# A two-layer cross-attention decoder: another order in the opening, the norm scale applied by token row, high parts read straight from PSUM

### What does this kernel compute?

```python
def _L0_xattn_ref(value, key, query, mask, ...):
    v = value.reshape(B, -1, HEADS, HEAD_DIM) @ wv
    k = key.reshape(B, -1, HEADS, HEAD_DIM) @ wk
    q = query.reshape(B, -1, HEADS, HEAD_DIM) @ wq
    scores = jnp.einsum('bqhd,bkhd->bhqk', q, k)
    scores = jnp.where(mask == 0, jnp.float32(-1e+20), scores)
    attn = jax.nn.softmax(scores / jnp.sqrt(jnp.float32(EMBED)), axis=-1)
    out = jnp.einsum('bhqk,bkhd->bqhd', attn, v).reshape(B, S, E)
    attention = out @ w_out + b_out
    x = layernorm(attention + query, g1, beta1)
    ff = jax.nn.relu(x @ w_ff1 + b_ff1) @ w_ff2 + b_ff2
    return layernorm(ff + x, g2, beta2)
...
    h = _layernorm(x, ln1_g, ln1_b)
    x = x + _mha(h, h, h, sa_wq, sa_bq, ..., tgt_mask)
    h = _layernorm(x, ln2_g, ln2_b)
    x = x + _mha(h, encoder_outputs, encoder_outputs, ca_wq, ca_bq, ..., None)
    h = _layernorm(x, ln3_g, ln3_b)
    ff = jax.nn.relu(h @ ff_w1 + ff_b1) @ ff_w2 + ff_b2
    return x + ff
...
    x = _L0_xattn_ref(ctx_1024, ctx_1024, x, mask0, ...)
    x = _L1_xattn_ref(x, ctx_1024, mask1, ...)
```

### Which lines change?

- The scale g of every norm is applied by VectorE by token row, in step lz: (y - mean) * g, ahead of the 1/sqrt; ln then multiplies by it. A new load rows3 brings g4, g3 and g2 to the places of b_res0, g0 and be0. ScalarE adds only the shift after the transposition, and writes the high part hT[:, s, 0] straight from PSUM; VectorE makes the low part from PSUM, the shift and the high part in one instruction for each half.
- Epsilon is added by VectorE in ls, no longer by GpSimd in lr; the residual of norm 0 takes one GpSimd addition a half, where it took a multiplication and an addition.
- Opening: a third of the loads of k_raw goes out on ScalarE's queue; ScalarE runs a one-element exponential before it waits; VectorE writes the rows of mask0 in a fixed place, and clears the second lane of k_raw after q0_w, not before; the second run of fillers has 3 matmuls, not 5.
- Costs, earliest times and the ranks of the scheduler are new, so all five engines' orders are. The load of mask1, with no earliest time before, has 32.9 us; x0 goes from 29.5 to 15.7, sides from 27 to none, ff1_00 from 21.9 to 4.6, ff2_1 from 171.5 to 93.6.

```diff
@@ -49,9 +49,11 @@
 ROWS = {"rows0": ["b_res0", "g0", "be0", "b_ff0"],
         "rows1": ["g1", "be1", "b_o1", "bv1"],
         "rows2": ["bv2", "b_o2", "b_ff1"],
-        "sides": ["g0", "g2", "g3", "g4", "be0", "be2", "be3", "be4"]}
-TOKEN_ROWS = ["rows0", "rows1", "rows2"]
+        "rows3": ["g4", "g3", "g2"],
+        "sides": ["be0", "be2", "be3", "be4"]}
+TOKEN_ROWS = ["rows0", "rows1", "rows2", "rows3"]
 RI = {n: i for i, n in enumerate(sum((ROWS[k] for k in TOKEN_ROWS), []))}
+RI["g4"], RI["g3"], RI["g2"] = RI["b_res0"], RI["g0"], RI["be0"]
 ROWS_OF = {n: k for k in TOKEN_ROWS for n in ROWS[k]}
...
@@ -72,12 +74,12 @@
 SIDES = (0, 2, 3, 4)
-WARM_US, WARM_SHARE, WARM_MOST, WARM_FIRST, WARM_NEXT = 0.22, 0.6, 40, 7, 5
+WARM_US, WARM_SHARE, WARM_MOST, WARM_FIRST, WARM_NEXT = 0.22, 0.6, 40, 7, 3
 COST = {
-    ("tensor", "qp"): 0.87, ("scalar", "qp"): 0.72, ("vector", "qp"): 0.66,
...
@@ -148,15 +150,14 @@
             p.add(A, ("split", n, 0, i), "split", [(G, ("load", n, 0))])
             p.add(G, ("split", n, 0, i), "split", [(A, ("split", n, 0, i))] + before)
     for n, kb in LOAD_KB.items():
-        first = ([(G, EARLIER[n])] if n in EARLIER else []) + ([(V, ("mk", 0, 0))] if n == "mask1" else [])
+        first = ([(G, EARLIER[n])] if n in EARLIER else []) + ([x for s in range(LANES) for x in ((G, ("rx", 0, s)), (V, ("lz", 0, s)), (G, ("be", 0, 0)))] if n == "rows3" else [])
         p.add(G, ("load", n, 0), "load", first, kb=kb, own=2 * COST[G, "load"] if n == "kraw1" else 0.0)
     dense(("fold", 0, 0), "fold", [(G, ("load", "w_out", 0))], [A])
-    p.add(V, ("m1", 0, 0), "m1", [(G, ("load", "mask1", 0)), (V, ("mk", 0, 0))])
+    p.add(V, ("m1", 0, 0), "m1", [(G, ("load", "mask1", 0))])
     dense(("m1", 1, 0), "m1", [(V, ("m1", 0, 0))], [A])
     dense(("m1", 2, 0), "swap", [(V, ("m1", 0, 0))], [A])
     dense(("m1", 3, 0), "swap", [(A, ("m1", 1, 0))], [A])
     dense(("turn", 0, 0), "turn", [(G, ("load", "sides", 0))], [V])
-    p.add(V, ("mk", 0, 0), "mk")
     p.add(G, ("be", 0, 0), "be", [(G, ("load", "rows0", 0))])
     for s in range(LANES):
...
@@ -706,22 +702,22 @@
                 return None
             return (q_stacked if before[0] == "q" else k_stacked)[before[2]], stacks_through(before[1])
+        def raw_pairs(r, first, last):
+
+            dst = k_raw[r::PARTS, 0, 2 * first:2 * last].rearrange("p (c n) t -> p c (n t)", n=2)
+            return dst, dram["ctxT"][0].rearrange("(i c) t -> i c t", c=PAIRS)[:, first:last]
+
         with nc.Block() as blk:
             @blk.sync
             def _(sp):
-                def raw_pairs(s, first, last, name):
-
-                    rows_of = dram["ctxT"][s].rearrange("(i c) t -> i c t", c=PAIRS)[:, first:last]
-                    for r in range(R_ROWS):
-                        dst = k_raw[r::PARTS, s, 2 * first:2 * last].rearrange("p (c n) t -> p c (n t)", n=2)
-                        sp.dma_start(dst, rows_of).then_inc(landed[name], 16)
-
                 sp.dma_start(consts[:], dram["consts"]).then_inc(landed["consts"], 16)
                 sp.wait_ge(raw_cleared, 1)
-                raw_pairs(0, 0, 1, "kraw0_first")
+                for r in (0, 1):
+                    sp.dma_start(*raw_pairs(r, 0, 1)).then_inc(landed["kraw0_first"], 16)
                 sp.wait_ge(raw_cleared, 2)
-                raw_pairs(0, 1, PAIRS, "kraw0")
+                for r in (0, 1):
+                    sp.dma_start(*raw_pairs(r, 1, PAIRS)).then_inc(landed["kraw0"], 16)
                 for step in BY["sync"]:
                     kind, l, s = step[:3]
...
@@ -847,38 +851,26 @@
                         last.then_inc(res_ready.sem, 1)
                     elif kind == "lr":
-                        if not past("pool", stats.sem, stats.after(("ls", l, s))):
-                            pool.wait_ge(stats.sem, stats.after(("ls", l, s)))
-                        nc.gpsimd.tensor_scalar(vare[:, s], mv[:, s, :, 1], EPS, None, ALU.add
-                                                ).then_inc(eps_added.sem, 1)
-                        pool.wait_ge(eps_added.sem, eps_added.after(step))
+                        if not past("pool", eps_added.sem, eps_added.after(("ls", l, s))):
+                            pool.wait_ge(eps_added.sem, eps_added.after(("ls", l, s)))
                         nc.gpsimd.tensor_tensor(rstd[:, s], vare[:, s], minus_half[:], ALU.pow
                                                 ).then_inc(rstd_ready.sem, 1)
-                    elif kind == "rs" and l == 0:
-
-                        if not past("pool", ln_done.sem, ln_done.after(("ln", 0, s))):
-                            pool.wait_ge(ln_done.sem, ln_done.after(("ln", 0, s)))
-                        for t in range(TT):
-                            last = nc.gpsimd.tensor_tensor(res[:, s, t], hx[:, s, t], row[:, RI["g0"]], ALU.mult)
-                        last.then_inc(norm_scaled[s], 1)
-                        pool.wait_ge(norm_scaled[s], 1)
-                        pool.wait_ge(biases_joined, 1)
-                        for t in range(TT):
-                            last = nc.gpsimd.tensor_tensor(res[:, s, t], res[:, s, t], row[:, RI["b_ff0"]], ALU.add)
-                        last.then_inc(res_ready.sem, 1)
                     elif kind == "rs":
-                        if l == 1:
+                        if l < 2:
                             if not past("pool", ln_done.sem, ln_done.after(("ln", l, s))):
                                 pool.wait_ge(ln_done.sem, ln_done.after(("ln", l, s)))
                         else:
                             if not past("pool", evac(("o", l - 2, s)).sem, evac_count(("o", l - 2, s))):
                                 pool.wait_ge(evac(("o", l - 2, s)).sem, evac_count(("o", l - 2, s)))
-                        b = {1: "b_o1", 3: "b_o2", 4: "b_ff1"}[l]
+                        if l == 0:
+                            if not past("pool", biases_joined, 1):
+                                pool.wait_ge(biases_joined, 1)
+                        b = {0: "b_ff0", 1: "b_o1", 3: "b_o2", 4: "b_ff1"}[l]
                         if not past("pool", landed[ROWS_OF[b]], 16):
                             pool.wait_ge(landed[ROWS_OF[b]], 16)
                         for t in range(TT):
-                            last = nc.gpsimd.tensor_tensor(res[:, s, t], y[:, s, t], row[:, RI[b]], ALU.add)
+                            last = nc.gpsimd.tensor_tensor(res[:, s, t], (y if l else hx)[:, s, t], row[:, RI[b]], ALU.add)
                         last.then_inc(res_ready.sem, 1)
             @blk.scalar
...
@@ -887,6 +879,13 @@
                 act.dma_start(xT(0), dram["xT"][0].rearrange("p f t -> p (f t)")).then_inc(landed["xT0"], 16)
                 act.dma_start(mask0_raw, dram["mask0"].partition_broadcast(MAX_ROWS)).then_inc(landed["mask0"], 16)
+                act.wait_ge(raw_cleared, 1)
+                act.dma_start(*raw_pairs(2, 0, 1)).then_inc(landed["kraw0_first"], 16)
+                act.wait_ge(raw_cleared, 2)
+                act.dma_start(*raw_pairs(2, 1, PAIRS)).then_inc(landed["kraw0"], 16)
+
+                act.wait_ge(warm_ready, 1)
+                nc.scalar.activation(probs[:, 0, 0, 0, 0:1], warm_in[:, 0, 0:1], ACT.Exp)
                 act.wait_ge(landed["cols"], 16)
                 act.wait_ge(less_ready, 1)
                 for step in BY["scalar"]:
...
@@ -949,9 +948,9 @@
                         if not past("act", evac(("turn", 0, 0)).sem, evac_count(("turn", 0, 0))):
                             act.wait_ge(evac(("turn", 0, 0)).sem, evac_count(("turn", 0, 0)))
                         for f in range(FT):
-                            g, b = (FT * (l + n * len(SIDES)) + f for n in range(2))
-                            nc.scalar.activation(h_full[:, s, f], d[:, f], ACT.Identity, bias=side_col[:, b:b + 1],
-                                                 scale=side_col[:, g:g + 1]).then_inc(ev, 1)
+                            b = FT * l + f
+                            last = nc.scalar.activation(hT[:, s, 0, f], d[:, f], ACT.Identity, bias=side_col[:, b:b + 1])
+                        last.then_inc(h_hi.sem, 1)
                     elif kind == "ff1":
                         for other in range(LANES):
                             if not past("act", ctx_lo.sem, ctx_lo.after(("ct", 0, other))):
...
@@ -985,16 +984,20 @@
                 nc.vector.memset(k_raw[:, 0, 0:2], 0.0).then_inc(raw_cleared, 1)
                 nc.vector.memset(k_raw[:, 0, 2:SLOTS], 0.0).then_inc(raw_cleared, 1)
                 nc.vector.memset(q0_w.rearrange("p c (x r) -> p c x r", r=PARTS)[:, :, :, R_ROWS:PARTS], 0.0)
-                nc.vector.memset(k_raw[:, 1], 0.0).then_inc(raw_cleared, 1)
                 dve.wait_ge(landed["consts"], 16)
                 nc.vector.tensor_reduce(less[:], ident.rearrange("p (i r) -> p r i", r=PARTS)[:, 1:R_ROWS], AX.X, ALU.add,
                                         negate=True).then_inc(less_ready, 1)
```

(111 more changed lines are left out.)

20 lines of the change are left out of this document (11 added, 9 removed), and 7 rows, old and new, of tables (COST, LOAD_KB).

### Where does the old version spend its time?

The page is one execution under the profiler, slowest core; times in us unless marked ns, Lnnn a source line. Parts: engine busy times, 40 slices in busy tenths (PEclk is TensorE's granted clock), DMA queues, the critical chain, the costliest instruction groups (busy, mean ns, idle before and its releaser), DMA issues.

```text
span 224.1 us, 3901 instructions; the slowest of 8 cores (220.3 to 224.1 us)
## 1 busy us (share of the span) xinstructions
PE 195.9 (87%) x1560; PEld 135.2 (60%) x1561; DVE 154.2 (69%) x273; ACT 101.5 (45%) x161; POOL 72.3 (32%) x104
## 2 busy tenths in 40 slices
PE   8669558949969999888999998999788998999994
PEld 3225324525449899665866656677354554789993
DVE  7498967994894216787998877568997977641001
ACT  0756249845653624121325555640227767361210
POOL 4757453780575856342000114102100005040000
PEclk9988889995999999999999999999999999999999
DMA  4761250530271421052160500052321003100011
GB/s 115 237 184 60 82 178 18 190 108 3 73 263 31 173 81 50 0 203 81 45 239 6 167 10 3 3 185 105 140 99 48 3 7 110 80 0 3 0 47 47
DMA packets 7457, 19.47 MB, mean 87 GB/s; under 512 B 1164, under 2 KB 1564, under 8 KB 7088
## 3 DMA queue, kind: packets, MB, share of 16 engines
q0 software_dynamic: 2512, 10.69, 14.4%
q1 hardware_dynamic: 4632, 8.26, 10.5%
q10 hardware_dynamic: 296, 0.28, 0.4%
HBM read 12.02 MB, written 0.52 MB: 56 GB/s over the span
## 4 chain that ended last, share of the span: by engine, by line
PE 56%; DVE 29%; ACT 4%; issue 3%; POOL 3%; DMA 2%; SPq 1%; DVEq 0%; ACTq 0%; POOLq 0%
PE one_ps L1203 13%; PE one_ps L1357 9%; DVE m_tok L1088 9%; PE pair_ps L1397 7%; PE one_ps L1415 6%; PE pair_ps L1392 5%; PE one_ps L1339 5%; PE one_ps L1294 3%; PE one_ps L1209 3%; DVE hx L1190 3%; DVE nm_tok L1110 3%; DVE normal_t L1131 2%; ACT probs L978 2%; DVE pv_t L1120 2%; PE pair_ps L1209 1%
## 5 line engine op out<-in xcount | busy, mean ns | idle before, releaser
L1088 DVE TENSOR_REDUCE m_tok<-pair_ps 128x4 f32<-128x1024 f32 x48 | 56.8, 1214 | 6.8 <-PE pair_ps L1397 6.7
L978 ACT ACTIVATE probs<-pair_ps 128x1024 f32<-128x1024 f32 x48 | 47.1, 1020 | 28.2 <-PE pair_ps L1397 26.0
L1357 PE MATMUL one_ps<-ff_w,hid 128*128 128x256 f32 x128 | 29.4, 379 | 0.0
L1146 DVE TENSOR_TENSOR y<-one_ps,res 128x512 f32<-128x512 f32 x10 | 6.9, 691 | 31.2 <-PE one_ps L1357 23.7
L1203 PE MATMUL one_ps<-hT,ff_w 128*128 128x256 f32 x192 | 26.4, 292 | 1.2 <-DVE hT L1068 1.2
L1397 PE MATMUL pair_ps<-k_stack,q_stack 64*128 64x256 f32 x192 | 24.1, 338 | 3.4 <-DVE k_stack L1019 2.2
L1203 PEld LDWEIGHTS one_ps<-hT,ff_w 128*128 128x128 f32 x192 | 24.2, 189 | 2.7 <-issue 2.3
L1357 PEld LDWEIGHTS one_ps<-ff_w,hid 128*128 128x128 f32 x128 | 23.6, 190 | 2.9
L962 ACT ACTIVATE hid<-one_ps,col 128x256 f32<-128x256 f32 x32 | 13.4, 470 | 26.2 <-PE one_ps L1203 26.2
L1415 PE MATMUL one_ps<-probs,v_ones 128*32 128x256 f32 x384 | 25.0, 388 | 0.0
L1397 PEld LDWEIGHTS pair_ps<-k_stack,q_stack 64*128 64x128 f32 x192 | 15.9, 191 | 13.5 <-issue 5.4
(11 more groups left out here) (115 smaller groups left out, 294.3 us busy)
## 6 DMA issues: line engine op xcount, KB each, us to landing
q_stack<-qT SPq DMA_DIRECT2D x12, 256.0 KB, 2.5
ff_w<-in_ff POOLq DMA_DIRECT2D x4, 512.0 KB, 5.4
ff_w<-in_ff POOLq DMA_DIRECT2D x2, 1024.0 KB, 7.6
ff_w<-in_qkv POOLq DMA_DIRECT2D x2, 768.0 KB, 5.0
k_stack<-kT SPq DMA_DIRECT2D x6, 256.0 KB, 2.5
k_stack<-ctxT SPq DMA_DIRECT2D x6, 256.0 KB, 2.5
row<-in_rows POOLq DMA_DIRECT2D x2, 512.0 KB, 4.0
probs<-in_ctxT POOLq DMA_DIRECT2D x3, 256.0 KB, 4.7
```

The lines of the kernel that those rows point to most:

```text
L978: nc.scalar.activation(probs[:, UNIT["probs", key], kt].rearrange("p n s -> p (n s)"), pair_ps[:, UNIT["pair", step]].rearrange("p h k s - ...
L1088: nc.vector.tensor_reduce(found, pair_ps[:, UNIT["pair", step]], AX.X, ALU.max).then_inc(taken(step).sem, 1)
L1357: mm = nc.tensor.matmul(d[:, t], hid[:, k, P * t:P * t + P], ff2_w[:, l, k], start=(k == t == 0), stop=(k == NF - 1), skip_group_check=True)
```

### What were the times without the change?

| | |
|---|---|
| Median of 3 runs | 226.27 us (225.74 to 227.33) |
| The profiled execution's own time | 226.29 us |
| Its span, slowest core (core 4) | 224.1 us (cores 220.3 to 224.1) |
| TensorE matmul busy | 195.9 us (87%) |
| VectorE busy | 154.2 us (69%) |
| ScalarE busy | 101.5 us (45%) |
| GpSimd busy | 72.3 us (32%) |
| Chain that ended last | TensorE 56%, VectorE 29%, ScalarE 4%, nothing shown 3%, GpSimd 3%, DMA 2% |
| Matmuls on the constant tile (line 1209), the two largest groups | 11.6 us and 9.8 us |

### What happened to the run time?

Change in run time: -2.9%.

| | Before | Changed |
|---|---|---|
| Median | 226.0 us (225.71 to 227.33, 4 runs) | 219.77 us (218.98 to 219.98, 4 runs) |
| Ratio, with its 95% interval | 1 | 0.9707 (0.966 to 0.9753) |
| Profiled execution: slowest core's span | 224.1 us | 218.0 us |
| Spans of all cores | 220.3 to 224.1 us | 213.4 to 218.0 us |

The change makes the kernel 6.2 us faster. From the page of the changed kernel, its slowest core (core 3): busy time by engine, the chain that ended last, and three groups of instructions.

The account below looks back on a forecast made before the run. VectorE and waits between engines were taken to bound the opening and first attention, later mostly TensorE. Terms: 226.3 - 3.5 (opening) - 1.5 (norms) + 1.2 (added scalings) = 222.5 us, range 218.5 to 227.0 us.

Parts of the forecast that it names:

- Opening, counted at 3.5 us: Before the first scores: mask1's 4.4 us on VectorE and ScalarE's 1.28 us table load leave the path, 3.5 of 5.7 us gained.
- Norms, counted as 1.5 us gained and 1.2 us lost: Eight hl steps lose a cast and a hop, 1.5 us gained; 16 new VectorE scalings delay the other lane's maxima, 1.2 us lost.
- the way to a slower kernel: All steps reordered: mask1's 4.4 us lands before 60 us where VectorE is full, opening's gain lost, 2 us new waits, 228.5 us.

Follow-up runs that it names:

- one bad place: Kernel before, own order, with mask1's load and its VectorE, TensorE and ScalarE steps moved to the changed kernel's places: 235.47 us, ratio 1.0381.

### Why was the prediction right, and where a step of it was wrong?

The direction and the range were right: forecast was 222.5 us (218.5 to 227.0), measured 219.8 us, 6.2 us faster where 3.8 were counted. That the time fell in the range owes something to luck: the largest single gain that was found stood in no term of the sum.

**The main cause.** The gain comes from the new order of steps together with the norms that do less on GpSimd, and from neither alone. With the changed code in the old order the kernel took 227.4 us, with the new order and the old norms 227.6 us, with both 219.8 us, against 226.0 us before. As far as it was taken apart, what the pair removes are holds of VectorE behind GpSimd, instructions that last several times their shortest while GpSimd works beside them, and for which TensorE waits. All that VectorE's instructions take above the shortest of their kind is 19.6 us before, 19.6 with the new code in the old order, 16.4 with the new order and the old norms, and 12.5 with both (medians of the cores). Two parts were measured in the changed kernel by undoing them: the residual of norm 0 done twice over on GpSimd, as long as its old form, cost 4.8 us (224.5 us), and the work on mask1 back in the opening cost 2.7 us (222.5 us). They do not add up to the whole, since each shifts what collides later.

**Opening, counted at 3.5 us.** The prediction took VectorE's 4.4 us of mask1 work and ScalarE's 1.28 us table load off the path and counted 3.5 of the 5.7 us. The first scores did come 3.4 us earlier. But the part with the table load brought nothing that the runs can tell: with all of the fixed opening undone (k_raw's loads on one queue, no early exponential, mask0's rows and the clearing of k_raw in their old places, 5 fillers) the changed kernel took 218.7 us, and with the new fixed opening alone the kernel before took 225.9 us. The part with mask1 was worth 2.7 us. The prediction said that this work "can be done in VectorE's later idle time"; it was done at 44.5 us in a full stretch, and cost 2.29 us there instead of 4.43, as GpSimd did no arithmetic beside it.

**Norms, counted as 1.5 us gained and 1.2 us lost, and this is the step that failed.** It looked only at the cast, a hop between engines and VectorE's new scalings. The diff also takes one of two GpSimd operations out of norm 0's residual, and the prediction left it out, so that it stood at nothing. That was the costliest single item: putting its length back cost 4.8 us, most of it by one VectorE instruction that went from 0.42 to 4.84 us and for which TensorE waited 3.1 us. The whole of the new norms is worth 7.8 us in the new order (227.6 to 219.8 us), where the sum had 0.3; 3 us of it are not explained. In the old order the new code, norms and fixed opening together, gained nothing (226.0 to 227.4 us), and the stage after attention 1 took 1.9 us more there; how much of that is the scalings, counted at 1.2 us, and how much a stretch at half clock was not taken apart. In the new order that stage is as long as before (68.1 us against 68.0), so the 1.2 us do not show.

**The new order, counted at nothing.** It entered only as the way to a slower kernel, at 228.5 us, by mask1's work landing in a full stretch. The times of the two halves came close to that (227.4 and 227.6 us), but not by that mechanism: in the first mask1 stayed in the opening, and in the second the loss sat behind GpSimd's residual, where 45.4 us passed from the first feed-forward product to the scores of attention 1 instead of 37.7. For both together the order gained. 1.9 us of it came in attention 1, where GpSimd's weight splits no longer stand beside the softmax's rows; that stage takes 42.8 us before, 41.5 us with the new order and the old norms, 43.2 us with the new code in the old order and 41.0 us with both, so most of its gain is the order's; that the splits are the reason was not tested.

**Fillers and clock.** The prediction did not price the clock. The time at half clock fell from 13.7 to 6.8 us (medians up to 110 us). Holding the clock up in the old kernel with more fillers gave 226.2 us, no gain, though the time at half clock was no longer there (0 to 6.8 us a core). So a higher clock alone does not make the difference; whether it adds to the gain once the waits are shorter was not tested.

### What carries over to other kernels?

Read an engine's share of the span as nothing about whether its length matters: look for VectorE instructions that last several times their shortest, and see what GpSimd does beside them; here 0.17 us became 4.24. Then try to move or shorten the GpSimd work that stands beside VectorE's small instructions on the path. A schedule fitted to one set of durations does not keep its gain with another: test order and code crossed, four ways, and try a moved step by its reverse as well, since one bad place cost 9.5 us here. An earlier start in the opening is worth only what is still there at the next meeting point: here 2.3 us at the first scores left nothing that could be measured at the end.

### What did the runs show of the hardware that was not expected?

- A VectorE instruction of 16 elements a partition, with two inputs in on-chip memory (SBUF), takes 0.17 us alone and 4.2 us beside a run of GpSimd operations. The Trainium skill, page "SBUF — State Buffer", section "Who interferes with whom", says that a VectorE instruction with two SBUF inputs contends with a GpSimd instruction that reads SBUF. By that, this trace agrees: 4.23 us against 0.17. In its summary the page has the later one blocked until the first finishes. Here it was held through three or four GpSimd instructions in a row, to 24.03 us where the third ended at 23.99; the measurement decides.
- Whether it is held hangs on little. On one core of the changed kernel the instruction began 0.50 us ahead of GpSimd's addition and was done in 0.18 us, on another it began 0.50 us ahead as well and took 4.24. What tells them apart does not show in the trace. The four held cores were 1.4 us slower at least than any of the others.
- A hold of this kind comes with half clock on TensorE: in the changed kernel the four held cores have 6.8 us of it, beginning at 20.6 to 22.2 us, while TensorE stands idle for the held instruction (idle from 19.8 to 24.1 us on core 3), and lasting past the hold; the others have 0 to 6.8 us, elsewhere.
